# Cross-attention inside a fused transformer block: the low part of 32 rows moved by transfers, softmax divisions and a diagonal on ScalarE, a batch's deviations taken in one piece

## The chip, the cores and the metric

The kernel runs on one core of one Trainium2 chip. The metric is the device time of one execution in microseconds, a median of several runs. The engines work on queues of their own and meet by semaphores: TensorE (PE; PEld is its weight load), VectorE (DVE), ScalarE (ACT), GpSimd (POOL) and SyncE (SP), which here issues every DMA.

## The reference, cut to what matters

The program computes a block of three parts with residuals; the change is in the first.

```python
x = x + xattn(ctx_768, layernorm(x))      # 8 batches: 1601 context rows of 192, 64 latents of 256, 4 heads of 64
x = x + rwkv_mixer(layernorm(x))
x = x + experts(layernorm(x))

# xattn
xn = (ctx - mean) * rsqrt(var + 1e-5) * g + b
k, v = split(concat([xn @ Wkv.T, latents @ Wlkv.T]))
attn = softmax(where(mask, scale * rmsnorm(q) @ rmsnorm(k).T, -max))     # 64 queries, 1601 + 64 keys, per head
out  = (attn @ v) @ Wo.T + bo
```

## The kernel before, in words

A batch is 13 tiles of context rows (12 of 128 and one of 65). Two tiles make a group; 7 groups make a batch (`NG` = 7; the last group, g = 6, has the one tile of 65 rows), 56 groups the whole attention. One loop over u = 0 to 69 stands in every engine's program, with its own selection of steps; group u is worked on in round u, and its exponentials and value sums come 11 rounds later (`SUM`), its shift by the maximum 9 rounds later (`SHIFT`), while the statistics of the context rows run 12 groups ahead (`LEAD`). Every queue runs strictly in the order in which the steps are written, and each step waits for semaphores.

The products with the context are made with float32r operands split into a high and a low part, from a copy of the context that is loaded already turned (`ctxT`, two buffers: channels 0 to 127, and channels 128 to 191 with rows for the deviations and the mask). For group n the tile `xs[n % 3]` holds four blocks: the high part of the first 128 channels (ScalarE, `split_high`, L1108), their low part (POOL, `split_rest`, L472), and two blocks of 96 rows with the high part of the other 64 channels and the extra rows (L1109), under each of which, in partitions 96 to 127, stands the low part of 32 channels (VectorE, `split_side`, L1388, two subtractions of 32x256). TensorE's `keys(n)` makes ten products of 128x512 from it: keys and raw scores of a group in two banks of PSUM.

Then the group goes round two engines. ScalarE squares the keys (`square_keys`, L1126); VectorE sums the squares by head (`key_sums`, L1397) and takes the maximum with a floor (L1400, the tile `kguard`); POOL raises to the power -1/2 (`key_scales`, L483, the tile `kr`, 8 columns); VectorE multiplies the scores by it (`norm_scores`, L1409, from PSUM) and keeps a running maximum (`running_max`, L1422 to L1432). In the order of VectorE's queue a round is: shift of an older group (L1445), key sums, in some rounds `evac_sum`, `evac_latent_out` and `max_diagonal`, `split_side` of group u + 2, statistics of group u + 12 (L1334, L1338), `norm_scores(u)`, `running_max(u)`; in rounds with g = 2 and 3 the shift stands behind the key sums.

POOL's round is `split_rest(u + 2)`, then in g = 2 the second half of the next batch's `context_scales` (L447 to L452: variance plus epsilon, its power -1/2, the floor, the deviation; 7 columns), in g = 4 `sd_low`, then `key_scales(u)`, and in g = 0 behind it the first half (6 columns). The deviations are turned by TensorE (`turn_sd`, g = 3), copied by ScalarE (`evac_sd`) and spread into a row of `ctxT` by two DMAs (`spread_sd`, L338), for which the next batch's first split waits. SP's other loads stand batch by batch.

At a batch's end VectorE divides by the softmax sums: `evac_sum` (L1453 to L1457, in g = 3) makes 1/sum and multiplies the value sums of both head pairs, `evac_latent_out` (L1463, g = 4) the latents' part. `max_diagonal` (L1436, L1437, g = 1) takes the column maxima and writes them on a diagonal, which TensorE spreads over partitions.

Of the kernel before, what the change touches and what calls it, by code (L numbers as in the profile page):

```python
# [22 lines left out]
P = 128  # L23
# [48 lines left out]
def build(nc, a, out):  # L72
    x_dram = a["x"].rearrange("b t d -> (b t) d").rearrange("(i p) d -> p i d", p=P)
    out_dram = out.rearrange("b t d -> (b t) d").rearrange("(i p) d -> p i d", p=P)
    with ExitStack() as ctx:
# [102 lines left out]
        cguard = sb("cguard", [P, 2, FULL + 1])  # L178
        sdT = sb("sdT", [FULL + 1, P])
        sd_part = sb("sd_part", [FULL + 1, 2, P], F32R)  # L180
# [57 lines left out]
        sd_rest = sem("sd_rest"); xs_split = sem("xs_split"); xs_rest = sem("xs_rest"); xs_side = sem("xs_side")  # L238
        k_mm = sem("k_mm"); k_sq = sem("k_sq"); k_ss = sem("k_ss"); k_r = sem("k_r"); s_norm = sem("s_norm"); s_max = sem("s_max")
        ls_mm = sem("ls_mm"); ls_evac = sem("ls_evac")  # L240
        max_ready = sem("max_ready"); maxT_mm = sem("maxT_mm"); max_diag = sem("max_diag"); mbc_mm = sem("mbc_mm"); mbc_evac = sem("mbc_evac")
        shifted = sem("shifted"); exp_done = sem("exp_done")
        y_part = sem("y_part"); y_mm = sem("y_mm"); y_evac = sem("y_evac"); olat_mm = sem("olat_mm"); olat_evac = sem("olat_evac")
# [69 lines left out]
        def _(sp):  # L313
# [8 lines left out]
            def load_turned(b):  # L322

                if b >= 2:
                    sp.wait_ge(xs_rest, NG * (b - 1))
                    sp.wait_ge(xs_side, NG * (b - 1))
                for c in range(2):
                    sp.dma_start(ctxT[b % 2][0:CH[c], c, 0:S], a["p_ctxT"][b][c * P:c * P + CH[c], :]).then_inc(ctxT_in[b % 2], 16)
                if b == 0:
                    sp.wait_ge(mask_ready, 1)  # L330
                sp.dma_start(ctxT[b % 2][MASK_ROW:MASK_ROW + 1, 1, :].rearrange("o (p m) -> o p m", m=MPIECE),
                             mask_flat[b * P // B:(b + 1) * P // B, :]).then_inc(ctxT_in[b % 2], 16)
# [18 lines left out]
            load_turned(0)  # L351
# [3 lines left out]
            for b in range(B):  # L355
                if b + 2 < B:
# [7 lines left out]
                if b + 1 < B:  # L364
                    load_turned(b + 1)
                if b + 2 < B:
# [3 lines left out]
                if b == 0:  # L370
                    for dst, src in (
                        (wo[:], a["t_Wo"].rearrange("(c p) n -> p c n", p=P)),
                        (bo[:], a["L0_xattn_bo"].rearrange("(o d) -> o d", o=1)),
                        (sums[:], a["c_sums"]), (pick[:], a["c_pick"]), (headsel[:], a["c_head"]),
                        (wx0[:], a["t_W_x0"].rearrange("(c p) n -> p c n", p=P)),
# [17 lines left out]
                if b + 1 < B:  # L393
                    spread_sd(b + 1)
# [1406 lines left out]
```

## Time and profile before

| | |
|---|---|
| median of three runs | 522.01 us (521.84 to 523.51) |
| the profiled execution | 520.81 us, of it span 519.0 |
| before the loop over groups | 0 to 46 us |
| the 56 groups | 46 to 324 us |
| rest of the attention, mixer, experts | 324 to 519 us |
| a steady batch of seven groups | 201.0 to 236.2 us |

The span runs from the first to the last instruction. In the chain of waits the profile follows back from the last instruction what released each one; in a timeline a line is a start, a duration, an engine, a source line and the operation, and the bracket at its end tells how long the engine had stood idle before and who ended that. DVE is VectorE, ACT ScalarE.

### The profile page before, as it was taken

How to read it: one execution, taken by the hardware profiler on the slowest of the kernel's cores; microseconds unless marked ns; L12 is line 12 of the kernel's file. 1: busy time of each engine (PE TensorE's matmuls, PEld its weight loads, DVE VectorE, ACT ScalarE, POOL GpSimd, SP SyncE). 2: the span in 40 equal slices, each digit the busy share in tenths (PEclk: the TensorE clock that was granted, in tenths of full speed). 3: DMA queues.
4: the chain of work that ended last, by engine and by line, in shares of the span. 5: the costliest groups of instructions: out<-in, count | busy, mean ns of one | idle time of the engine just before them, and what ended most of it. 6: DMA issues, size and time to landing. Idle time of an engine off the chain costs nothing.

```text
span 519.0 us, 6624 instructions
## 1 busy us (share of the span) xinstructions
PE 431.1 (83%) x2042; PEld 334.5 (64%) x2042; DVE 405.3 (78%) x969; ACT 237.8 (46%) x547; POOL 250.3 (48%) x264
## 2 busy tenths in 40 slices
PE   3786557779799889887998988887997877899996
PEld 0364335567677677675786867774474765678885
DVE  5847799999999999999988896625659556887776
ACT  0238645267466564664654744331233125335551
POOL 5451956658558557576484553001431232445550
PEclk9999988889999999999899999899999988889999
DMA  8605842022141041222200000920000000000001
GB/s 248 179 1 148 237 135 56 2 90 53 51 141 50 3 141 50 76 67 58 90 3 1 1 1 15 406 97 0 0 2 0 1 0 0 1 1 1 0 2 41
DMA packets 23976, 31.80 MB, mean 61 GB/s; under 512 B 2955, under 2 KB 19653, under 8 KB 23941
## 3 DMA queue, kind: packets, MB, share of 16 engines
q1 hardware_dynamic: 23940, 31.38, 19.6%
q8 instruction: 16, 0.26, 0.2%
q14 instruction: 20, 0.16, 0.1%
HBM read 30.69 MB, written 0.52 MB: 60 GB/s over the span
## 4 chain that ended last, share of the span: by engine, by line
DVE 34%; PE 30%; POOL 21%; issue 8%; ACT 4%; DMA 2%; SPq 1%; DVEq 0%; POOLq 0%; ACTq 0%
PE bank L573 29%; POOL kr L483 12%; DVE kss L1397 5%; DVE arena L1409 4%; DVE arena L1445 3%; DVE split_b L1388 3%; POOL crs L448 3%; DVE cst L1334 2%; DVE arena L1604 2%; DVE arena L1618 1%; DVE kguard L1400 1%; POOL split_b L472 1%; DVE big L1319 1%; POOL cguard L449 1%; DMA mask_in<-in_p_mask 1%
## 5 line engine op out<-in xcount | busy, mean ns | idle before, releaser
L573 PE MATMUL bank<-keyq,split_b 128*128 128x512 f32 (+2 forms) x724 | 171.0, 384 | 21.2 <-DVE split_b L1678 6.7
L573 PEld LDWEIGHTS bank<-keyq,split_b 128*128 128x128 f32 (+1 forms) x724 | 124.7, 194 | 51.3 <-issue 18.0
L483 POOL TENSOR_TENSOR kr<-kguard,neg_half 128x8 f32<-128x8 f32 (+1 forms) x56 | 94.4, 1686 | 103.5 <-DVE kguard L1400 103.1
L573 PE MATMUL bank<-arena 128*128 128x193 f32 (+4 forms) x528 | 103.4, 340 | 18.5 <-ACT arena L1133 9.0
L573 PEld LDWEIGHTS bank<-arena 128*128 128x128 f32 (+2 forms) x528 | 86.9, 195 | 31.1 <-issue 13.9
L1126 ACT ACTIVATE arena<-bank 128x512 f32<-128x512 f32 (+1 forms) x56 | 31.5, 563 | 59.9 <-PE bank L573 59.4
L573 PE MATMUL bank<-split_b,keyq 128*128 128x512 f32 x204 | 51.7, 405 | 0.1
L1409 DVE TENSOR_TENSOR arena<-bank,kr 128x512 f32<-128x512 f32 (+1 forms) x56 | 36.1, 645 | 19.3 <-POOL kr L483 19.1
L1388 DVE TENSOR_TENSOR split_b<-arena,split_b 32x256 fp32r<-32x256 f32 (+1 forms) x112 | 48.0, 428 | 2.5
L573 PEld LDWEIGHTS bank<-split_b,keyq 128*128 128x128 f32 x204 | 39.1, 197 | 8.0 <-DVE split_b L1669 0.2
L472 POOL TENSOR_TENSOR split_b<-arena,split_b 128x256 fp32r<-128x256 f32 (+1 forms) x56 | 38.2, 682 | 10.1 <-ACT split_b L1109 10.0
L1119 ACT ACTIVATE arena<-arena,crs 128x192 f32<-128x192 f32 (+1 forms) x104 | 41.4, 443 | 0.0
L1108 ACT ACTIVATE split_b<-arena 128x256 fp32r<-128x256 f32 (+1 forms) x56 | 21.8, 389 | 34.0 <-DMA arena<-sd_part 33.6
L1397 DVE TENSOR_REDUCE kss<-arena 128x8 f32<-128x512 f32 (+1 forms) x56 | 35.8, 640 | 0.3 <-ACT arena L1126 0.2
L1445 DVE TENSOR_TENSOR arena<-arena,side 128x512 f32<-128x512 f32 x48 | 32.6, 685 | 1.5 <-ACT side L1142 1.5
L546 POOL TENSOR_TENSOR keyq<-arena,keyq 128x512 fp32r<-128x512 f32 x17 | 22.9, 1346 | 22.5 <-ACT keyq L1251 22.3
L1334 DVE BATCH_NORM_STATS2 cst<-arena 128x6 f32<-128x192 f32 (+1 forms) x104 | 32.3, 349 | 1.4
L1133 ACT ACTIVATE arena<-arena 128x512 f32<-128x512 f32 x48 | 29.5, 620 | 5.9 <-DVE arena L1445 5.9
L1109 ACT ACTIVATE split_b<-arena 96x512 fp32r<-96x512 f32 (+1 forms) x56 | 32.0, 571 | 0.0
L1688 DVE SCALAR_TENSOR_TENSOR arena<-bank,side,arena 128x256 f32<-128x256 f32 x64 | 27.8, 478 | 0.3 <-PE bank L573 0.3
L550 POOL TENSOR_TENSOR keyq<-arena,keyq 128x256 fp32r<-128x256 f32 x17 | 15.8, 928 | 23.2 <-ACT keyq L1256 23.2
L1288 ACT ACTIVATE split_b<-arena 128x512 fp32r<-128x512 f32 x17 | 10.8, 633 | 30.7 <-DVE arena L1673 16.4
(222 smaller groups left out, 620.5 us busy)
## 6 DMA issues: line engine op xcount, KB each, us to landing
arena<-in_ctx SPq DMA_DIRECT2D x16, 576.0 KB, 4.4
arena<-in_p_ctxT SPq DMA_DIRECT2D x8, 800.5 KB, 6.7
arena<-in_p_ctxT SPq DMA_DIRECT2D x8, 400.2 KB, 7.1
arena<-in_p_experts SPq DMA_DIRECT2D x1, 2688.0 KB, 18.4
arena<-in_p_experts SPq DMA_DIRECT2D x1, 2304.0 KB, 12.2
arena<-in_p_experts SPq DMA_DIRECT2D x1, 1536.0 KB, 6.4
X<-in_x SPq DMA_DIRECT2D x1, 512.0 KB, 3.7
arena<-in_t_Wlkv SPq DMA_DIRECT2D x1, 512.0 KB, 7.0
```

The costliest lines, as they stand in the source:

```text
L472: pool.tensor_tensor(v[:, 1, 0:k], raw[:, 0], v[:, 0, 0:k].bitcast(F32), ALU.subtract).then_inc(xs_rest, 1)
L483: pool.tensor_tensor(kr[0:r, n % 2, 0:k], kg_[0:r, n % 2, 0:k], neg_half[0:r, 0:4 * k].rearrange("p (t h) -> p t h", h=H), ALU.pow).then_i ...
L573: return nc.tensor.matmul(out_, l, r, start=start, stop=stop, skip_group_check=shared)
L1109: A(xs[n % 3][0:96, 2:4, 0:k], ctxT[b % 2][0:96, 1:2, 256 * g:256 * g + k].broadcast_to([96, 2, k]), ACT.Copy).then_inc(xs_split, 1)
L1119: A(xh[b % 4][0:rows(t), t, 0:DC], xh[b % 4][0:rows(t), t, 0:DC], ACT.Copy, scale=crs[0:rows(t), b % 2, t:t + 1])
L1126: A(ksq[n % 2][0:r, 0:k, :], bank[0:r, key_banks(n):key_banks(n) + k, 0:D], ACT.Square).then_inc(k_sq, 1)
L1133: A(v[:, 2 * g:2 * g + 2, :], v[:, 2 * g:2 * g + 2, :], ACT.Exp).then_inc(exp_done, 1)
L1334: last = V.bn_stats(cst[0:rows(t), n % 2, i, :], xh[b % 4][0:rows(t), t, 0:DC])
L1388: last = V.tensor_tensor(v[96:P, 2 + j, 0:k], side_[32 * j:32 * j + 32], v[32 * j:32 * j + 32, 2 + j, 0:k].bitcast(F32), ALU.subtract)
L1397: then(V.tensor_reduce(kss[0:r, n % 2, 0:k].rearrange("p t h -> p (t h)"), ksq[n % 2][0:r, 0:k, :].rearrange("p t (h d) -> p (t h) d", h=H ...
L1409: V.tensor_tensor(sn[b % 2][0:r, 2 * g:2 * g + k, :].rearrange("p t (h q) -> p t h q", h=H), bank[0:r, key_banks(n):key_banks(n) + k, D:2 ...
L1445: V.tensor_tensor(v[:, 2 * g:2 * g + 2, :], v[:, 2 * g:2 * g + 2, :], mbc[:].unsqueeze(1).broadcast_to([P, 2, D]), ALU.subtract).then_inc( ...
```

## The change

The low part of the 32-row pieces is now subtracted for 64 rows at once on POOL, into a tile of its own (`side_low`, two slots), behind `split_rest` in every round. SP moves it with two DMAs a group into partitions 96 to 127 of `xs` (`move_side`); `keys` waits for these transfers. VectorE's `split_side` is gone. ScalarE's second copy becomes a step of its own (`split_small`), with the wait for the deviations, and for the first group of a batch it stands behind the square. The exponentials move to the front of ScalarE's round. The products with 1/sum and the diagonal are scaled copies on ScalarE (`evac_sum`, `evac_latent_out`, both in g = 3, and `max_diagonal` in g = 1); VectorE keeps the reductions and the reciprocal. `context_scales` runs once a batch, 13 columns, in g = 2 ahead of `key_scales`, and without the floor, which `key_sums` now computes from the variance. SP's loads are spread over the rounds.

```diff
+            def move_side(n):
+                k = 256 if n % NG < NG - 1 else TAIL
+                sp.wait_ge(xs_side, n + 1)
+                for j in range(2):
+                    sp.dma_start(xs[n % 3][96:P, 2 + j, 0:k].bitcast(F32), side_low[32 * j:32 * j + 32, n % 2, 0:k].bitcast(F32)).then_inc(side_in[n % 3], 16)
...
+            for u in range(groups):
+                b, g = divmod(u, NG)
+                if u + 2 < groups:
+                    move_side(u + 2)
+                if g == 0 and b + 2 < B:
...
                     load_context(b + 2, 0)
+                if g in (1, 2) and b + 1 < B:
+                    load_turned(b + 1, g - 1)
+                if g == 4 and b + 1 < B:
+                    spread_sd(b + 1)
+                if g == 4 and b + 2 < B:
...
                     load_context(b + 2, 1)
...
-            def context_scales(b, part):
-                pool.wait_ge(caggr, 2 * b + part + 1)
+            def context_scales(b):
+                pool.wait_ge(caggr, 2 * b + 2)
...
+                then(pool.tensor_tensor(crs[:, k], cve[:, k], neg_half[:, 0:FULL + 1], ALU.pow))
...
                 pool.tensor_tensor(v[:, 1, 0:k], raw[:, 0], v[:, 0, 0:k].bitcast(F32), ALU.subtract).then_inc(xs_rest, 1)
+                pool.wait_ge(xs_small, n + 1)
+                if n >= 2:
+                    pool.wait_ge(side_in[(n - 2) % 3], 32 * ((n - 2) // 3 + 1))
+                pool.tensor_tensor(side_low[:, n % 2, 0:k], raw[0:SMALL, 1], v[0:SMALL, 2, 0:k].bitcast(F32), ALU.subtract).then_inc(xs_side, 1)
...
                 if g == 2 and b + 1 < B:
-                    context_scales(b + 1, 1)
+                    context_scales(b + 1)
...
-                if g == 0 and b + 1 < B:
-                    context_scales(b + 1, 0)
...
                 pe.wait_ge(xs_rest, n + 1)
-                pe.wait_ge(xs_side, n + 1)
+                pe.wait_ge(side_in[n % 3], 32 * (n // 3 + 1))
...
+            def max_diagonal(b):
+                act.wait_ge(col_max, b + 1)
+                for pair in range(NPAIR):
+                    last = A(diag[:, pair, :], ident[:], ACT.Copy, scale=qmax[:, pair:pair + 1])
+                last.then_inc(max_diag, 1)
+            def evac_sum(b):
+                act.wait_ge(rl_ready, b + 1)
+                if b:
+                    act.wait_ge(yT_mm, b)
+                for pair in range(NPAIR):
+                    last = A(ysb[:, pair, :], y_bank[:, pair * D:pair * D + ROW], ACT.Copy, scale=rl[:, pair:pair + 1])
+                last.then_inc(y_evac, 1)
...
+                if 0 <= u - SUM < groups:
+                    exponentials(u - SUM)
                 if u + 2 < groups:
                     split_high(u + 2)
+                    if g != 5:
+                        split_small(u + 2)
                 if u < groups:
                     scale_context(u)
-                if 0 <= u - SUM < groups:
-                    exponentials(u - SUM)
                 if u < groups:
                     square_keys(u)
+                if g == 5 and u + 2 < groups:
+                    split_small(u + 2)
...
+                if g == 1 and 1 <= b <= B:
+                    max_diagonal(b - 1)
...
+                if g == 3 and 2 <= b <= B + 1:
+                    evac_sum(b - 2)
+                    evac_latent_out(b - 2)
...
-                if u + 2 < groups:
-                    split_side(u + 2)
```

## Rows read from the trace of the kernel before

**Rows 1.** The page's chain of waits by line: share of the span.
```profile
PE bank L573 29%; POOL kr L483 12%; DVE kss L1397 5%; DVE arena L1409 4%; DVE arena L1445 3%; DVE split_b L1388 3%; POOL crs L448 3%; DVE cst L1334 2%; DVE arena L1604 2%; DVE arena L1618 1%; DVE kguard L1400 1%; POOL split_b L472 1%; DVE big L1319 1%; POOL cguard L449 1%; DMA mask_in<-in_p_mask 1%
```

**Rows 2.** Table by stretch: length; busy PE, PEld, DVE, ACT, POOL (instructions); clock; DMA; GB/s.
```profile
201.00:236.17 35.17, 30.52 (x160) 24.61 (x158) 32.81 (x85) 21.28 (x54) 22.08 (x24) 1.00 0.24 72
```

**Rows 3.** Timeline (start, us, engine, line): `norm_scores` of that batch, g = 2 to 2.
```profile
201.01 0.69 DVE L1409 TENSOR_TENSOR arena<-bank,kr 128x512 f32<-128x512 f32 x1 [0.63 <-POOL kr L483]
...
206.46 0.66 DVE L1409 TENSOR_TENSOR arena<-bank,kr 128x512 f32<-128x512 f32 x1
...
210.99 0.69 DVE L1409 TENSOR_TENSOR arena<-bank,kr 128x512 f32<-128x512 f32 x1
...
215.79 0.69 DVE L1409 TENSOR_TENSOR arena<-bank,kr 128x512 f32<-128x512 f32 x1 [0.16 <-POOL kr L483]
...
220.49 0.39 DVE L1409 TENSOR_TENSOR arena<-bank,kr 65x256 f32<-65x256 f32 x1
...
225.50 0.69 DVE L1409 TENSOR_TENSOR arena<-bank,kr 128x512 f32<-128x512 f32 x1 [0.16 <-POOL kr L483]
...
230.93 0.67 DVE L1409 TENSOR_TENSOR arena<-bank,kr 128x512 f32<-128x512 f32 x1
...
236.17 0.69 DVE L1409 TENSOR_TENSOR arena<-bank,kr 128x512 f32<-128x512 f32 x1 [0.63 <-POOL kr L483]
```

**Rows 4.** Timeline, VectorE in the plain step from 210.99 on.
```profile
211.72 0.69 DVE L1424 TENSOR_TENSOR arena<-arena 128x512 f32<-128x512 f32 x1
212.33 0.69 DVE L1445 TENSOR_TENSOR arena<-arena,side 128x512 f32<-128x512 f32 x1
212.93 0.68 DVE L1397 TENSOR_REDUCE kss<-arena 128x8 f32<-128x512 f32 x1
213.64 0.17 DVE L1400 SCALAR_TENSOR_TENSOR kguard<-kss,cguard 128x8 f32<-128x8 f32 x1
213.84 0.85 DVE L1388 TENSOR_TENSOR split_b<-arena,split_b 32x256 fp32r<-32x256 f32 x2
```

**Rows 5.** Timeline, POOL: `kr` of groups 3, 5, 6 and 1.
```profile
203.31 1.64 POOL L483 TENSOR_TENSOR kr<-kguard,neg_half 128x8 f32<-128x8 f32 x1 [1.63 <-DVE kguard L1400]
...
213.89 1.87 POOL L483 TENSOR_TENSOR kr<-kguard,neg_half 128x8 f32<-128x8 f32 x1 [2.24 <-DVE kguard L1400]
...
218.41 1.23 POOL L483 TENSOR_TENSOR kr<-kguard,neg_half 65x4 f32<-65x4 f32 x1 [1.95 <-DVE kguard L1400]
...
228.81 1.67 POOL L483 TENSOR_TENSOR kr<-kguard,neg_half 128x8 f32<-128x8 f32 x1
```

**Rows 6.** Timeline: POOL's subtraction against VectorE's maximum, in a later batch.
```profile
267.90 0.72 POOL L472 TENSOR_TENSOR split_b<-arena,split_b 128x256 fp32r<-128x256 f32 x1
...
268.06 1.12 DVE L1422 TENSOR_TENSOR arena<-arena 128x512 f32<-128x512 f32 x1
...
268.60 0.69 POOL L447 TENSOR_SCALAR cve<-cmv 128x7 f32<-128x7 f32 x1
```

**Rows 7.** Timeline, POOL: `split_rest` behind a `kr`; a power of 16 columns.
```profile
29.01 2.92 POOL L464 TENSOR_TENSOR qkr<-qkr,neg_half 128x16 f32<-128x16 f32 x1
...
215.72 0.73 POOL L472 TENSOR_TENSOR split_b<-arena,split_b 128x256 fp32r<-128x256 f32 x1
```

**Rows 8.** Timeline, VectorE: the four splits ahead of the loop.
```profile
45.58 2.18 DVE L1388 TENSOR_TENSOR split_b<-arena,split_b 32x256 fp32r<-32x256 f32 x4
```

**Rows 9.** Timeline: the ten products of a group, and a square.
```profile
203.68 0.60 ACT L1126 ACTIVATE arena<-bank 128x512 f32<-128x512 f32 x1 [2.23 <-PE bank L573]
...
205.71 2.55 PE L573 MATMUL bank<-keyq,split_b 128*128 128x512 f32 x10
```

**Rows 10.** Timeline: spreading the deviations, who waits; DMA issues: KB, us to landing.
```profile
205.95 1.66 SPq L338 DMA_DIRECT2D arena<-sd_part  x2
...
208.88 0.42 ACT L1108 ACTIVATE split_b<-arena 128x256 fp32r<-128x256 f32 x1 [4.60 <-DMA arena<-sd_part]
...
arena<-mask_flat SPq DMA_DIRECT2D x8, 6.6 KB, 7.1
```

More of the change, by code:

```diff
@@ L177, in build @@
         csd = sb("csd", [P, FULL + 1])
[L178 removed]
         sdT = sb("sdT", [FULL + 1, P])
+        side_low = sb("side_low", [SMALL, 2, 256], F32R)
         sd_part = sb("sd_part", [FULL + 1, 2, P], F32R)
@@ L354, in _ @@
             spread_sd(0)
-            for b in range(B):
-                if b + 2 < B:
+            move_side(0)
+            move_side(1)
+            for u in range(groups):
[3 more added lines that the diff above has]
+                if g == 0 and b + 2 < B:
                     if b + 2 >= 4:
@@ L1136, in exponentials, with evac_latent_out @@
                     A(lat_tile(b), lat_tile(b), ACT.Exp).then_inc(exp_done, 1)
+            def max_diagonal(b):
[5 more added lines that the diff above has]
+                act.wait_ge(rl_ready, b + 1)
+                if b:
+                    act.wait_ge(yT_mm, b)
+                for pair in range(NPAIR):
+                    last = A(ysb[:, pair, :], y_bank[:, pair * D:pair * D + ROW], ACT.Copy, scale=rl[:, pair:pair + 1])
+                last.then_inc(y_evac, 1)
+            def evac_latent_out(b):
+                act.wait_ge(olat_mm, b + 1)
+                if b:
+                    act.wait_ge(o_mm, b)
+                for pair in range(NPAIR):
+                    last = A(olat[:, pair, :], misc[:, pair * P:(pair + 1) * P], ACT.Copy, scale=rl[:, pair:pair + 1])
+                last.then_inc(olat_evac, 1)
             def evac_max(b):
@@ L1148, in evac_latent_scores @@
                     act.wait_ge(y_mm, b - 3)
-                A(lat_tile(b), spare_bank(b)[lat_rows(b), 0:D], ACT.Copy).then_inc(ls_evac, 1)
+                A(lat_tile(b), spare_bank(b)[lat_rows(b), 0:D], ACT.Copy, scale=DH ** -0.5).then_inc(ls_evac, 1)
             def evac_turned_sum(b):
@@ L1180, in _ @@
             evac_queries()
-            split_high(0)
-            split_high(1)
+            for n in range(2):
+                split_high(n)
+                split_small(n)
             for j in range(4):
@@ L1379, in refold_low_part @@
                 last.then_inc(refold_low, 1)
-            def split_side(n):
-                b, g = divmod(n, NG)
-                dve.wait_ge(xs_split, n + 1)
-                k = 256 if g < NG - 1 else TAIL
-                v, side_ = xs[n % 3], ctxT[b % 2][:, 1, 256 * g:256 * g + k]
-                for j in range(2):
-                    last = V.tensor_tensor(v[96:P, 2 + j, 0:k], side_[32 * j:32 * j + 32], v[32 * j:32 * j + 32, 2 + j, 0:k].bitcast(F32), ALU.subtract)
-                last.then_inc(xs_side, 1)
             def key_sums(n):
@@ L1543, in _ @@
                     evac_sum(b - 2)
-                if g == 4 and 2 <= b <= B + 1:
-                    evac_latent_out(b - 2)
                 if g == 1 and 1 <= b <= B:
```

109 lines of the change are left out of this document (48 added, 61 removed).

## The prediction

> **What bounds the kernel now.** I read the page's chain of waits first: among the engines that are not TensorE the largest entry is POOL's `kr` (L483, the -1/2 power of `key_scales`) with 12%, ahead of every VectorE line [rows 1]. The table by stretch for one steady batch, 35.17 us of seven groups, has VectorE (DVE) busy for 32.81, TensorE for 30.52, POOL for 22.08 and ScalarE (ACT) for 21.28 [rows 2]. So VectorE looks full, and the change takes work from it. The question is whether its time is the bound or only fills waits, and that is read from the order of the steps in the loop.
>
> I call a step g the time up to the start of `norm_scores` for group g; the eight starts of one batch give, for g = 3, 4, 5, 6, 0, 1, 2: 5.45, 4.53, 4.80, 4.70, 5.01, 5.43, 5.24 us, together 35.16 [rows 3]. The mark in brackets on a start tells that VectorE stood idle until POOL's `kr`: so it is for g = 5, 0 and 2. One plain step is a ring of two engines: from 210.99, maximum at 211.72, shift 212.33, key sums 212.93, guard 213.64 [rows 3, 4], `kr` from 213.89 [rows 5], and the next `norm_scores` 0.03 after `kr` ends. That is 0.73 + 0.61 + 0.60 + 0.71 + 0.25 = 2.90, and then `kr`. The 32-partition splits (0.85) and the batch statistics run while `kr` runs. With the 1.64 that `kr` takes where no 32x256 split starts just ahead of it, against 1.87 where one does [rows 5], the ring is 4.57 us without any split. Taking the split away therefore gives a plain step 0.2 us, not 0.9.
>
> **The change part by part.** *Splits off VectorE.* Seven pairs of 0.85 us a batch, 6 us [rows 4], and the two multiplications by 1/sum and the diagonal one. What they are worth is the distance of each start to the end of its `kr`. Group 3: `kr` ends at 203.31 + 1.64 = 204.95, the start is 206.46 [rows 3, 5]; VectorE alone held it, 1.48 us. Group 6: ends 219.64, start 220.49, 0.82. Group 1: ends 230.48, start 230.93, 0.42. Groups 5 and 0: 0.23 each by the shorter `kr`. Group 4: nothing, its 4.53 is the ring without a split already. Group 2 is held by POOL (below). Sum of the gains: 3.2 a batch. Ahead of the loop four splits go, 2.18 us once [rows 8]; there VectorE has statistics queued behind them and the first key sums behind those, so I count nearly all of it, 1.9.
>
> *The low part on POOL.* A `side_low` of 64x256 is added to every group behind `split_rest`, on POOL's queue ahead of `key_scales`. I take 0.72 for it from the 128x256 subtraction on that engine (0.73, [rows 7]): it goes by the elements of a row. POOL has room in a plain step (2.9 us between two `kr`). But its place is bad. `split_rest` starts as `kr` ends (215.72 against 215.76) and takes 0.73, in which VectorE does `norm_scores`, that reads PSUM [rows 5, 7]. The next POOL instruction then runs 216.41 to 217.13, and VectorE's maximum, two SBUF inputs, is due at 216.51. The trace shows such a meeting: POOL's subtraction at 267.90 to 268.62, and the maximum at 268.06 takes 1.12 instead of 0.69, so it worked from 268.49, 0.13 ahead of POOL's end; POOL's next instruction in turn took 0.69 behind the maximum [rows 6]. In a plain step the maximum is then held from 216.51 to 217.00: 0.49. If the maximum came first, the subtraction would meet the shift right behind it, for the same price; only a subtraction that waits till the key sums (one input) would cost nothing. Bounds: 0 and 0.49 a step; I take 0.49, as the row has the same two instructions.
>
> The Trainium skill (SBUF — State Buffer, § Who interferes with whom) states this lock: a VectorE instruction with two SBUF inputs and a POOL instruction that reads SBUF shut each other out, whichever starts second. It also has the lock held for the whole instruction. By that the shift in group 3, which would now fall 0.2 us behind the start of `kr`, would wait for the end of it, 1.2 us more in each of six batches, about 7 us. The trace speaks against that for the power: the second of the two splits from 213.84 on ran beside `kr` (213.89 to 215.76), and the pair still took 0.85 [rows 4, 5]; I go by the row.
>
> *Steps by this.* Group 3 (shift behind the guard): 4.57 - 0.60 + 0.49 = 4.46. Group 4: 4.57 + 0.49 = 5.06. Group 5: between 4.57 and 5.06, because the last split of a batch waits for the deviations' transfer and may come after the maximum: 4.9. Group 6: 4.70 - 0.82 + 0.45 = 4.3. Group 0: 5.01 - 0.23, and the three short maxima of the tail meet both POOL instructions, about +0.75: 5.5. Group 1 (no maximum ahead): 5.43 - 0.42 = 5.0.
>
> *Deviations in one piece.* Before, the first half ran behind `kr` of group 0 and was hidden; now all 13 columns stand ahead of `key_scales` in group 2. The power costs by the column: 8 take 1.64, 16 take 2.92 [rows 5, 7], so 13 take 2.4. From the end of group 1's `kr`: `split_rest` and `side_low` to 1.37, the sum held by the maximum until 2.04 (as in [rows 6]), the power to 4.55, the product to 4.9, `kr` 1.64: 6.6 in all, where before 236.17 - 230.48 = 5.7 [rows 3, 5]. Step 6.6. The guard multiplication that goes (part of that chain) is in it.
>
> Sum of the seven steps: 4.46 + 5.06 + 4.9 + 4.3 + 5.5 + 5.0 + 6.6 = 35.8, against 35.16: +0.6 a batch.
>
> *Work moved to ScalarE.* Six scaled copies a batch, each below the 0.60 of a 128x512 square from PSUM [rows 9], by its width some 0.3: 1.8, at most 3.6, on an engine busy 21.3 of 35.2. Their waits matter more: in group 3 ScalarE now stands until VectorE has the divisors (about 2.9 us behind the start that opens the step), and the exponentials, splits and scaling of its next round are queued behind, with the square of group 4. Four copies of 0.3, three queued pieces that I estimate at a square's 0.6 each, and the square: it ends at 6.5, and VectorE wants it at 4.46 + 0.73 + 0.49 + 0.61 + 0.60 = 6.9. Hidden, by 0.4; if that cover is gone, group 4 pays some tenths, 0.5 at most by the same terms. The diagonal in group 1 holds ScalarE likewise, under POOL's long group 2. The key floor from `cve`, the scale moved to the latent scores and the plain product for `qkg` are the same instructions: 0.
>
> *Transfers on SP.* Two per group behind one wait. The nearest pair, the deviations, took 1.66 to issue from 205.95, and ScalarE could go on at 208.88: 2.9 in all [rows 10]. A group's square is wanted two plain steps and 2.46 behind the `kr` at which its `split_rest` begins, 12.6 us; less 1.4 for the two subtractions and 2.55 + 0.60 for keys and square [rows 9] 8.0 are left. So 2.9 is hidden, and even 7. On SP's queue they stand ahead of context loads and the deviations' transfer; these move by 1 to 2 us, with one place where it shows: group 5 (counted) and the batch's first group (a rival).
>
> *The sum over the kernel.* Start -1.9. Batches 0 and 1 have no shift or divisions for nine groups: losses of the lock and of group 2 against a first half of the deviations that was exposed there: -0.1. Batches 2 to 5: +2.4. Batches 6 and 7: no statistics left to hide, so of the gains only group 3's rest and group 0's, against the same lock: +1.6 and +0.5. The tail, one ScalarE hop on the last batch's path: +0.2. Together +2.7. The profiled execution took 520.81 (span 519.0 and 1.8 around it), 1.2 below the median of 522.01; 520.8 + 2.7 = 523.5 there, and 524.5 on the scale of the median.
>
> **The rivals.** *No meeting on the port* (0.22): if `side_low` waits for the key sums, or does not hold the maximum, the lock's 0.49, 0.49, 0.33, 0.45, 0.75 and 0.5 go: 3.0 a batch over six batches' worth, 18 us: 506. For it: the margin between the two starts is 0.1 us. Against: [rows 6].
>
> *Late transfers at the head of a batch* (0.16), slower. The split of the next batch's group 0 waits for the deviations, and its pair is issued behind a context load. A small transfer behind large ones landed after 7.1 us [rows 10]. By the forecast the pair is asked for 2.7 us after `kr` of group 4; with 1.66 and 7.1 it lands at 11.4, keys and square end at 14.6, wanted at 12.1. It decides from a landing of some 4.6 us on; at 7.1 it costs 2 to 2.5 in each of about five batches: 536.
>
> *VectorE is the bound after all* (0.07): then everything taken from it shows until TensorE's 30.5 of 35.2 holds [rows 2]: 4.6 x 7 = 32 us, 490. The idle marks of rows 3 speak against it. The Trainium skill (Perfetto Trace Analysis, § Optimizing Scalar/DVE Operations) has it that handing work from a saturated VectorE to ScalarE may pay, and warns that POOL shares a port; a batch's idle marks agree with the warning rather than the gain.
>
> **How the numbers follow.** The forecast's own case (0.55) lies between 519 and 530: each step's 0.1 to 0.3 times 40 steps. A measurement here can tell about 0.3%, 1.6 us. Of this case 0.11 is faster by more, 0.19 within, 0.25 slower; with the rivals: faster 0.11 + 0.22 + 0.07 = 0.40, same 0.19, slower 0.25 + 0.16 = 0.41. The range 504 to 534 leaves out the last rival and the far half of the second.
>
> **What would show it.** In the changed profile: VectorE's busy time 60 us lower and its idle time before `norm_scores` far higher; the maxima near 1.15 us instead of 0.69 (right) or unchanged (first rival); group 2's step 6.6 with a power of 2.4; group 3's step near 4.5; first `norm_scores` about 2 us earlier; squares of a batch's first group in time (right) or late behind the transfer (second rival). I am wrong if the maxima are not held, or if the square of group 4 ends the wait in its step.

## The result and the profile after

The changed kernel takes 529.61 us in the median (527.09 to 530.99), the kernel before 522.75: a ratio of 1.0132, 95% interval 1.0095 to 1.0168. So it is slower by about 6.9 us. The profiled execution took 527.09 (the shortest of its four), its span 525.3 (before 519.0), and the 6.3 us between the two spans can be placed stage by stage. Lines of the code after carry other numbers: `kr` is L499, `norm_scores` L1453, `side_low` L488, the exponentials L1152.

| stage | before | changed | difference | forecast |
|---|---|---|---|---|
| start of the first `norm_scores` | 54.58 | 53.60 | -0.98 | -1.9 |
| batches 0 and 1 | 65.48 | 66.56 | +1.08 | -0.1 |
| batches 2 to 5 | 140.74 | 140.90 | +0.16 | +2.4 |
| batch 6 | 35.39 | 37.08 | +1.69 | +1.6 |
| batch 7, to its last `norm_scores` | 26.86 | 27.76 | +0.90 | +0.5 |
| drain: from there to the last `lsum` | 21.83 | 24.73 | +2.90 | +0.2 with the next |
| last `lsum` to the residual addition | 6.85 | 7.21 | +0.36 | |
| mixer and experts | 167.27 | 167.46 | +0.19 | 0 |

In batches 0 and 1 a single step makes the loss: the one of batch 1's group 0 takes 6.33 instead of 4.42, and the other thirteen together 0.8 less than before. The pair of `side_low` transfers for that group is issued behind a context load and three of the mixer's weights and lands 4.4 us after its issue (1.8 in the median over all pairs). TensorE waits for it, and VectorE then for the square. SP's queue, TensorE and VectorE:

```profile
73.92 1.20 SPq L339 DMA_DIRECT2D split_b<-side_low  x2
...
78.82 4.07 PE L586 MATMUL bank<-keyq,split_b 128*128 128x512 f32 x10 [6.67 <-DMA split_b<-side_low]
...
83.56 0.69 DVE L1441 TENSOR_REDUCE kss<-arena 128x8 f32<-128x512 f32 x1 [1.41 <-ACT arena L1145]
```

One steady batch of the changed kernel, the answer to [rows 2] (busy time of each engine in the stretch between two starts of group 3):

```profile
206.23:241.90 35.67, 30.20 (x158) 24.58 (x158) 26.56 (x68) 23.05 (x61) 24.53 (x25) 1.00 0.29 82
```

VectorE went from 32.81 busy to 26.56, POOL from 22.08 to 24.53, and the batch from 35.17 to 35.67. It is the longest of the three between such starts (35.46, 34.80 and 35.67); the kernel before takes 35.15 to 35.19. Over the kernel VectorE's busy time fell from 405.3 to 355.7 and the idle time ahead of `norm_scores` that `kr` ends rose from 19.1 to 58.4. The time taken off VectorE became waiting for POOL.

The eight starts, the answer to [rows 3] (start, duration, and in brackets the idle time before):

```profile
206.23 0.69 DVE L1453 TENSOR_TENSOR arena<-bank,kr 128x512 f32<-128x512 f32 x1
210.93 0.69 DVE L1453 TENSOR_TENSOR arena<-bank,kr 128x512 f32<-128x512 f32 x1 [0.95 <-POOL kr L499]
216.81 0.66 DVE L1453 TENSOR_TENSOR arena<-bank,kr 128x512 f32<-128x512 f32 x1
220.43 0.42 DVE L1453 TENSOR_TENSOR arena<-bank,kr 65x256 f32<-65x256 f32 x1 [0.30 <-POOL kr L499]
225.84 0.69 DVE L1453 TENSOR_TENSOR arena<-bank,kr 128x512 f32<-128x512 f32 x1 [0.94 <-POOL kr L499]
230.63 0.69 DVE L1453 TENSOR_TENSOR arena<-bank,kr 128x512 f32<-128x512 f32 x1 [0.94 <-POOL kr L499]
237.45 0.69 DVE L1453 TENSOR_TENSOR arena<-bank,kr 128x512 f32<-128x512 f32 x1 [2.65 <-POOL kr L499]
241.90 0.69 DVE L1453 TENSOR_TENSOR arena<-bank,kr 128x512 f32<-128x512 f32 x1
```

The steps are 4.70 (group 4), 5.88 (5), 3.62 (6), 5.41 (0), 4.79 (1), 6.82 (2) and 4.45 (3). Two have no bracket of `kr`: group 3, where VectorE alone is the limit, and group 5, where it stood for a load. The timeline of POOL through the steps of groups 2 and 3:

```profile
233.02 2.46 POOL L461 TENSOR_TENSOR crs<-cve,neg_half 128x13 f32<-128x13 f32 x1
235.78 1.64 POOL L499 TENSOR_TENSOR kr<-kguard,neg_half 128x8 f32<-128x8 f32 x1
...
238.07 0.74 POOL L488 TENSOR_TENSOR side_low<-arena,split_b 64x256 fp32r<-64x256 f32 x1
```

and of VectorE, its maximum in group 3's step:

```profile
238.18 1.18 DVE L1468 TENSOR_TENSOR arena<-arena 128x512 f32<-128x512 f32 x1
```

The power of 13 columns stands ahead of `kr` (2.4 was forecast), and the maximum in group 3's step is held by `side_low`: 1.18 instead of 0.69, as in [rows 6]. In the same batch the maxima at 206.96 and 211.66, in the steps of groups 4 and 5, took 0.69.

Group 5's step in the timeline, first SP's queue (its issues):

```profile
203.16 6.32 SPq L339 DMA_DIRECT2D split_b<-side_low  x4
209.53 1.70 SPq L345 DMA_DIRECT2D arena<-sd_part  x2
211.27 0.51 SPq L318 DMA_DIRECT2D arena<-in_ctx  x1
```

then POOL:

```profile
213.15 0.73 POOL L488 TENSOR_TENSOR side_low<-arena,split_b 64x256 fp32r<-64x256 f32 x1 [1.56 <-ACT split_b L1128]
213.98 1.64 POOL L499 TENSOR_TENSOR kr<-kguard,neg_half 128x8 f32<-128x8 f32 x1
```

then VectorE:

```profile
215.99 0.62 DVE L1388 BATCH_NORM_STATS2 cst<-arena 128x6 f32<-128x192 f32 x2 [2.08 <-DMA arena<-in_ctx]
```

The second context load is issued behind the pair of group 6 and the deviations, at 211.27, and VectorE's statistics, which stand ahead of `norm_scores` in its queue, wait 2.08 for it. `kr` had ended at 215.62, so the step pays 216.81 - 215.65 = 1.16 of that.

The drain, the stage that was forecast at nearly nothing. TensorE's timeline before:

```profile
326.16 1.58 PE L573 MATMUL bank<-arena 128*128 128x193 f32 x8
...
331.84 2.41 PE L573 MATMUL bank<-arena 128*128 128x193 f32 x8 [0.59 <-DVE side L1457]
...
346.31 0.63 PE L757 MATMUL bank<-ident,side 128*128 128x128 f32 x4 [0.92 <-DVE side L1463]
```

TensorE after:

```profile
330.78 1.58 PE L586 MATMUL bank<-arena 128*128 128x193 f32 x8 [1.76 <-ACT arena L1152]
...
337.57 2.44 PE L586 MATMUL bank<-arena 128*128 128x193 f32 x8 [1.70 <-ACT arena L1152]
...
352.42 0.63 PE L770 MATMUL bank<-ident,side 128*128 128x128 f32 x4 [1.27 <-ACT side L1179]
```

ScalarE after:

```profile
329.51 0.69 ACT L1161 ACTIVATE side<-ident,qmax 128x128 f32<-128x128 f32 x2 [4.55 <-DVE qmax L1480]
330.11 0.61 ACT L1152 ACTIVATE arena<-arena 128x512 f32<-128x512 f32 x1
...
335.75 0.73 ACT L1170 ACTIVATE side<-bank,rl 128x193 f32<-128x193 f32 x2 [1.94 <-DVE rl L1499]
336.37 0.63 ACT L1179 ACTIVATE side<-bank,rl 128x128 f32<-128x128 f32 x2
336.87 1.17 ACT L1152 ACTIVATE arena<-arena 128x512 f32<-128x512 f32 x2
```

TensorE's three waits grew by 1.76, 1.11 and 0.35, together 3.2 (the third stands behind the last `lsum`, in the next stage). ScalarE stands 4.55 for the column maxima, with an exponential behind them in its queue whose scores were shifted before; TensorE's sums wait for that exponential, and the matmul that spreads the new maximum is queued behind the sums. Then the same again with the divisions. The chain of waits of the changed kernel breaks off within the span (its shares add up to 48%), so it is not set against [rows 1].

### The profile page after: what moved, and what is told of

It is laid out like the page before. It is cut to its first block and busy times, and to the rows that moved or that the text cites. A ratio compares the mean times of both kernels' runs of the same rounds, so it can differ in the third digit from the quotient of the medians.

```text
span 525.3 us, 6731 instructions
## 1 busy us (share of the span) xinstructions
PE 435.5 (83%) x2042; PEld 341.9 (65%) x2042; DVE 355.7 (68%) x833; ACT 250.4 (48%) x595; POOL 272.1 (52%) x280
## 3 DMA queue, kind: packets, MB, share of 16 engines
q1 hardware_dynamic: 29316, 34.67, 21.8%
## 5 line engine op out<-in xcount | busy, mean ns | idle before, releaser
L586 PEld LDWEIGHTS bank<-keyq,split_b 128*128 128x128 f32 (+1 forms) x724 | 126.6, 196 | 53.4 <-issue 18.5
L499 POOL TENSOR_TENSOR kr<-kguard,neg_half 128x8 f32<-128x8 f32 (+1 forms) x56 | 87.4, 1560 | 72.7 <-DVE kguard L1444 72.2
L586 PEld LDWEIGHTS bank<-arena 128*128 128x128 f32 (+2 forms) x528 | 88.3, 197 | 34.0 <-ACT arena L1152 22.8
L1453 DVE TENSOR_TENSOR arena<-bank,kr 128x512 f32<-128x512 f32 (+1 forms) x56 | 36.4, 650 | 58.7 <-POOL kr L499 58.4
L488 POOL TENSOR_TENSOR side_low<-arena,split_b 64x256 fp32r<-64x256 f32 (+1 forms) x56 | 44.1, 787 | 8.6 <-ACT split_b L1128 8.5
L1152 ACT ACTIVATE arena<-arena 128x512 f32<-128x512 f32 x48 | 29.8, 629 | 2.0 <-DVE arena L1488 1.6
L1468 DVE TENSOR_TENSOR arena<-arena 128x512 f32<-128x512 f32 x32 | 28.0, 875 | 1.1
L453 POOL TENSOR_SCALAR rs<-mv 128x2 f32<-128x2 f32 (+1 forms) x6 | 1.4, 229 | 45.6 <-DVE mv L1366 45.5
```

Source lines behind the costliest of these rows:

```text
L488: pool.tensor_tensor(side_low[:, n % 2, 0:k], raw[0:SMALL, 1], v[0:SMALL, 2, 0:k].bitcast(F32), ALU.subtract).then_inc(xs_side, 1)
L499: pool.tensor_tensor(kr[0:r, n % 2, 0:k], kg_[0:r, n % 2, 0:k], neg_half[0:r, 0:4 * k].rearrange("p (t h) -> p t h", h=H), ALU.pow).then_i ...
L586: return nc.tensor.matmul(out_, l, r, start=start, stop=stop, skip_group_check=shared)
L1152: A(v[:, 2 * g:2 * g + 2, :], v[:, 2 * g:2 * g + 2, :], ACT.Exp).then_inc(exp_done, 1)
L1453: V.tensor_tensor(sn[b % 2][0:r, 2 * g:2 * g + k, :].rearrange("p t (h q) -> p t h q", h=H), bank[0:r, key_banks(n):key_banks(n) + k, D:2 ...
```

## Experiments

"Loop" is the time from the first to the last `norm_scores`, "drain" from there to the last `lsum`, each from the run's own trace; the ratio is to the kernel before, timed on the same chip, with its 95% interval.

| kernel | first | loop | drain | clock in the drain | ratio |
|---|---|---|---|---|---|
| before | 54.58 | 268.47 | 21.83 | 0.92 | 1 |
| before, once more | 56.25 | 268.68 | 20.33 | 1.00 | |
| changed | 53.60 | 272.30 | 24.73 | 0.93 | 1.0132 (1.0095 to 1.0168) |
| changed, once more | 53.61 | 271.69 | 26.08 | 0.80 | 1.0150 (1.0121 to 1.0179) |
| drain's pieces on VectorE | 52.81 | 271.25 | 21.83 | 0.92 | 1.0068 (1.0033 to 1.0102) |
| POOL's added instruction cut | 53.66 | 257.81 | 25.28 | 0.86 | 0.9889 (0.9847 to 0.9931) |
| before, splits cut | 55.07 | 256.28 | 21.76 | 0.92 | 0.9775 (0.9728 to 0.9823) |
| low part back on VectorE | 55.36 | 263.70 | 27.07 | 0.81 | 1.0039 (1.0013 to 1.0065) |
| second context load earlier | 52.86 | 269.01 | 27.15 | 0.81 | 1.0131 (1.0086 to 1.0176) |
| deviations in two pieces | 53.11 | 270.56 | 25.67 | 0.87 | 1.0077 (1.0038 to 1.0116) |
| `side_low` on VectorE | 58.34 | 273.65 | 25.44 | 0.87 | 1.0236 (1.0190 to 1.0282) |
| low part on VectorE, two pieces, drain | 56.31 | 260.51 | 23.08 | 0.85 | 0.9880 (0.9845 to 0.9915) |
| best | 57.54 | 256.76 | 20.33 | 1.00 | 0.9838 (0.9797 to 0.9878) |
| best, start mended | 52.60 | 255.03 | 21.66 | 0.92 | 0.9737 (0.9711 to 0.9763) |

**The drain.**

```diff
-                if g == 1 and 1 <= b <= B:
+                if g == 1 and 1 <= b <= 7:
                     max_diagonal(b - 1)
...
-                if g == 3 and 2 <= b <= B + 1:
+                if g == 3 and 2 <= b <= 6 + 1:
                     evac_sum(b - 2)
                     evac_latent_out(b - 2)
```

These are ScalarE's calls; what they leave out VectorE does, with the multiplications of the kernel before.

> The changed kernel with the last batch's diagonal and the last two batches' divisions back on VectorE; all else as changed. In the changed kernel's trace the stretch from the last norm_scores to the last sum over the softmax (lsum) is 24.73 us, in the kernel before 21.83. Theory: in the drain ScalarE's diagonal and divisions stand ahead of exponentials whose shifted scores are ready long before, and TensorE has the next sums queued behind those exponentials; putting them back gives TensorE's 1.76 and 1.11 back: the stretch falls to about 21.9, and one hop of 0.35 behind it goes too, 3.2 us in all. Rival: the tail is longer because the loop hands over a different fill of the queues; then the stretch stays near 24.7 and the time near the changed kernel's.

The drain is 21.83, to the hundredth that of the kernel before, and the ratio falls by 0.0064, 3.3 us. TensorE's first two waits in this kernel's timeline:

```profile
327.18 1.58 PE L586 MATMUL bank<-arena 128*128 128x193 f32 x8 [0.83 <-ACT arena L1152]
...
332.86 2.21 PE L586 MATMUL bank<-arena 128*128 128x193 f32 x8 [0.59 <-DVE side L1506]
```

Counted from the last `norm_scores`, the first ends 1.76 earlier than in the changed kernel (327.18 - 324.06 = 3.12 against 330.78 - 325.90 = 4.88) and the second 2.87 (8.80 against 11.67), which is 1.76 + 1.11. The theory stands: the order on ScalarE's queue made the drain longer, not what the loop handed over.

**The same two kernels once more, for the clock.** No edit.

> The changed kernel once more, for the clock in its drain. Theory: with the diagonal and the divisions on ScalarE, TensorE stands idle longer there, and the granted clock falls for longer: mean clock of the 21.8 us behind the last norm_scores 0.92 or less, and 24.7 to 27.1 us from the last norm_scores to the last lsum (the five experiments with this drain had 0.77 to 0.84 and 25.3 to 27.2). The loop 271 to 273. Rival: the lower clock belongs to single executions of any kernel and the drain repeats as 24.7.

> The kernel before once more, for its clock: the stretch from the last norm_scores to lsum should be 21.8 again, at a mean clock of 0.92 or more. Open is the stretch of 15 us behind lsum, at full clock in the first trace and at half in most experiments, also in those with the drain on VectorE: if it is at half here too, lsum to the residual addition takes some 10.1 in place of 6.85, and the 3.3 us belong to no part of the change.

The table by stretch for the drain (busy times of PE, PEld, DVE, ACT and POOL, then the granted clock), the kernel before:

```profile
324.93:345.26 20.33, 18.66 (x114) 16.83 (x114) 9.48 (x22) 6.99 (x16) 0.00 (x0) 1.00 0.87 330
```

and the changed one:

```profile
325.30:351.38 26.08, 21.16 (x108) 18.56 (x107) 8.06 (x19) 8.64 (x22) 0.00 (x0) 0.80 0.68 257
```

The changed kernel's drain did not repeat as 24.7, and the kernel before took 20.33 where 21.8 was expected. At a like clock (0.92 and 0.93 in the first pair of traces) the two drains differ by the waits' 2.9. Of the seven drains in the table with the three pieces on ScalarE (24.7 to 27.2), six were granted 0.80 to 0.87; of the seven with them on VectorE (20.3 to 23.1), six were granted 0.92 to 1.00 and one 0.85. So TensorE's longer idle time goes with more of the lower level (1.2 GHz) in most traces, with an exception on either side, and the waits' 2.9 are the smaller end of what the pieces cost. Behind `lsum` the open question is answered: here the kernel before too runs 15 us at 0.66, and takes 9.35 from `lsum` to the addition in place of 6.85. Those 2.5 us belong to no part of the change.

**What the low part costs on POOL, and the splits on VectorE.** `side_low` for 4 columns from the fourth group on, in the changed kernel; the same cut of the two splits, in the kernel before; and the low part undone in the changed kernel.

```diff
+                w = k if n < 3 else 4
-                pool.tensor_tensor(side_low[:, n % 2, 0:k], ...)
+                pool.tensor_tensor(side_low[:, n % 2, 0:w], ...)
```

> The changed kernel with side_low computed for 4 columns only from the fourth group on (the low part of the 64 rows is left stale; this part of the computation is missing); waits and transfers stay whole. It prices POOL's added instruction. Theory: it costs where it holds a maximum (group 3's step 4.45 to 3.97, the latents' maximum 0.95 to 0.42) and in POOL's chain of group 2 (0.7 to 0.9): about 1.9 a batch, some 13 us in all. First rival, the lock as forecast in every step: 3.0 a batch over six batches, 18 us. Second rival: the steps are set by the transfers and loads behind SP, and the instruction costs nothing: under 2 us.

```diff
+                w = k if n < 3 else 4
-                    last = V.tensor_tensor(v[96:P, 2 + j, 0:k], ...)
+                    last = V.tensor_tensor(v[96:P, 2 + j, 0:w], ...)
```

> The kernel before with the low part of the 64 rows computed for 4 columns only from the fourth group on (the rest of it is left stale, so this part of the computation is missing). It measures by itself what taking the splits off VectorE is worth. Theory of the prediction (ring of VectorE and POOL): group 3's step 5.45 to about 4.0, group 6's 4.70 to 3.9, group 1's 5.3 to 4.9, groups 5 and 0 by 0.2, group 4 unchanged: 3.2 a batch in batches 2 to 5, less elsewhere, 14 to 18 us in all. Rival (VectorE is the bound): 0.8 in every step, 6 a batch, some 40 us. The start of the first norm_scores should not move by more than 0.5, as the first three splits stay whole.

```diff
-                pool.tensor_tensor(side_low[...], ...).then_inc(xs_side, 1)
-                    move_side(u + 2)
+                    split_side(u + 2)
-                pe.wait_ge(side_in[n % 3], 32 * (n // 3 + 1))
+                pe.wait_ge(xs_side, n + 1)
```

> The changed kernel with one part undone: the low part is computed by two 32-partition subtractions on VectorE again, straight into its place, without side_low and without SP's transfers; divisions and diagonal on ScalarE, deviations in one piece and the order of the loads stay as changed. Theory: the loop of the changed kernel, 272.3 from the first to the last norm_scores, loses what the added POOL instruction costs (14.5, measured with side_low cut) and gets back what the splits cost on VectorE: 0.85 in group 3's step, 0.2 in those that end with kr, about 1.3 a batch: 264 to 268. The tail stays at 24.7. Rival: VectorE's 6 us a batch come back whole, and the loop is longer than the changed kernel's: over 272.

With `side_low` cut the loop is 14.2 shorter than the mean of the two changed ones (272.0), though the cut instruction still takes 0.20 of its 0.73. Group 3's step is 3.97 instead of 4.45: the maximum there is no longer held (VectorE's timeline, group 3's step).

```profile
195.38 0.69 DVE L1469 TENSOR_TENSOR arena<-arena 128x512 f32<-128x512 f32 x1
```

Group 0's step falls from 5.41 to 4.95, group 2's from 6.81 to 6.29. In groups 4 and 6, where the maximum was not held, nothing much moves (4.70 to 4.58, 3.62 to 3.62).

With the splits cut in the kernel before, the loop is 12.3 shorter; the ring of VectorE and POOL said 14 to 18, VectorE as the bound 40. Both figures were for the whole of the splits, but their cut instructions still take about half of the time. In the table by line, the kernel before and this one:

```profile
L1388 DVE TENSOR_TENSOR split_b<-arena,split_b 32x256 fp32r<-32x256 f32 (+1 forms) x112 | 48.0, 428 | 2.5
...
L1389 DVE TENSOR_TENSOR split_b<-arena,split_b 32x4 fp32r<-32x4 f32 (+1 forms) x112 | 22.7, 202 | 2.5
```

So some 25 us were taken from VectorE, and half of that shows in the loop: nothing in group 4's step (4.53 in both), 0.23 in group 5's, more where VectorE alone held the step. Group 3's step went to 4.89 only (4.0 expected), since VectorE still has the divisions there, and group 6's to 4.28 (3.9), since there the cut pair takes 0.85 beside POOL's power of 65x4, and 0.32 to 0.33 in the other steps (VectorE's timeline):

```profile
177.24 0.85 DVE L1389 TENSOR_TENSOR split_b<-arena,split_b 32x4 fp32r<-32x4 f32 x2
```

In the one of batches 2 to 5 where the pair is no longer there than elsewhere, group 6's step is 3.74.

With the low part undone the loop is 263.7, 8.3 below the changed kernel although VectorE does 47 us of splits again, and 4.9 below the kernel before. So moving the low part alone costs 8.3 in the loop, and the rest of the change (divisions and diagonal on ScalarE, one piece, the other order of loads) gains 4.9 there, which the drain takes back.

**The order on SP, and the pieces.**

```diff
+                if g == 3 and b + 2 < B: ... load_context(b + 2, 1)
                 if g == 4 and b + 1 < B:
                     spread_sd(b + 1)
-                if g == 4 and b + 2 < B: ... load_context(b + 2, 1)
```

> The changed kernel with the second context load of batch b+2 issued in group 3, behind that group's pair, in place of group 4 behind the deviations; some 6 us earlier. Theory: VectorE's 8.5 us of waiting for in_ctx ahead of the statistics go; group 5's step falls from 5.2 to 5.9 us to about 4.7, group 6's rises from 3.6 to about 4.3, since POOL no longer gets ahead: 0.5 a batch, about 2.5 us in all. Rival 1: the load was the whole loss of group 5, 1 us a batch: 5 to 6 us. Rival 2: group 6's step takes all of it back (5.88 + 3.62 against 4.80 + 4.70 before, both 9.50): 0.

The statistics' wait is gone. In the table by line (busy time, mean ns, idle time before and what ended it) the changed kernel has

```profile
L1388 DVE BATCH_NORM_STATS2 cst<-arena 128x6 f32<-128x192 f32 (+1 forms) x104 | 32.0, 346 | 8.6 <-DMA arena<-in_ctx 8.5
```

and this one

```profile
L1388 DVE BATCH_NORM_STATS2 cst<-arena 128x6 f32<-128x192 f32 (+1 forms) x104 | 31.9, 345 | 0.0
```

Group 5's step is 4.57 to 4.91, group 6's 4.13 to 4.16, the loop 3.0 shorter: the first theory. The time did not follow: drain 27.15 in this trace, at a mean clock of 0.81, and a ratio like the changed kernel's, with an interval of 0.45% to each side. Whether the shorter loop brings the lower clock, or these four runs happened to have it, stays open.

```diff
-                    context_scales(b + 1)
+                    context_scales(b + 1, 1)
                 if g == 4 and b + 1 < B:
                     sd_low(b + 1)
                 key_scales(u)
+                if g == 0 and b + 1 < B:
+                    context_scales(b + 1, 0)
```

> The changed kernel with the deviations in two pieces again, six columns behind group 0's key_scales and seven ahead of group 2's. Theory: POOL's chain in group 2 is the step; six columns of power less, by 2.46 us for 13 against 1.64 for 8 about 1.0 us, take group 2's step from 6.82 to about 5.8, group 1's rises by 0.3 at most: 0.7 to 1.0 in each of seven batches, 5 to 7 us. Rival: the other engines use the long step to get ahead, and group 3 or 1 gives it back: under 2 us in all.

Group 2's step falls to 5.51 to 5.81 as expected, but group 1's rises by 0.55 (0.3 at most was expected), and batches 0 and 1 lose 1.9 against the mean of the changed ones: the loop is only 1.4 shorter, as the rival had it. By the ratios the kernel is some 3 to 4 us shorter than the changed one (the median is 525.77, the execution in the trace took 528.72). The first piece, which the kernel before could hide, now has two subtractions behind it and `kr` at their end (POOL's timeline):

```profile
225.21 1.34 POOL L463 TENSOR_TENSOR crs<-cve,neg_half 128x6 f32<-128x6 f32 x1
...
227.76 0.75 POOL L490 TENSOR_TENSOR side_low<-arena,split_b 64x256 fp32r<-64x256 f32 x1
228.62 1.64 POOL L501 TENSOR_TENSOR kr<-kguard,neg_half 128x8 f32<-128x8 f32 x1
```

```diff
-                pool.tensor_tensor(side_low[...], ...)
+                V.tensor_tensor(side_low[...], ...)
```

> The changed kernel with side_low (64x256) on VectorE in place of POOL, at the place in its queue where the split stood; SP's transfers stay. Theory: as with side_low cut (loop 257.8), plus some 0.42 on VectorE, hidden behind kr in all steps but group 3's (3.97 to 4.4) and in part group 6's: 0.5 a batch, so a loop near 261 against 272.3. Rival (the transfers, not POOL's instruction, hold the loop): 270 or more.

A miss: 273.65 instead of 261. The number is the rival's (270 or more), but the transfers by themselves are not the reason: they were whole with `side_low` cut, at 257.8. Batch 0 takes 37.73 instead of 32.59. Group 5's step is 6.5 to 7.2, and the statistics wait 14.2 for the context load (table by line):

```profile
L1384 DVE BATCH_NORM_STATS2 cst<-arena 128x6 f32<-128x192 f32 (+1 forms) x104 | 31.7, 341 | 14.2 <-DMA arena<-in_ctx 14.2
```

The pair that stands ahead of the load on SP now waits for VectorE, and VectorE then for the load. With the load in group 3 (best, below) the same step is 4.57.

**Versions.**

> The kernel with the low part undone (on VectorE, no transfers), and also the deviations in two pieces and the drain's diagonal and divisions on VectorE: so the kernel before with the divisions and the diagonal on ScalarE in the steady loop and the new order of loads. Theory: from the loop of 263.7 group 2's step of 6.12 falls to about 5.2, the others stay: about 258; tail 21.8; with the start of 55.4 the last lsum comes at about 335, against 344.9 in the kernel before: a ratio of 0.980 to 0.985. Rival: the gain of that loop came from the one piece, not from the moves to ScalarE, and two pieces bring the loop back to 268: ratio 1.0.

> Everything that the runs spoke for: side_low on VectorE, the deviations in two pieces, the second context load in group 3, the drain's diagonal and divisions on VectorE. Theory: from the loop of 261 another 3 for the load and 4 for the two pieces (with POOL's added instruction gone, the first piece hides behind kr): 254 to 256 against 268.5 in the kernel before; tail 21.8 as before: 13 to 15 us less than the kernel before, a ratio near 0.973. Rival: TensorE takes over as the bound of a batch (30.5 busy of 35.2 before), steps no longer shorten, ratio 0.985 or more.

> The best so far with its start mended: the first two low parts on POOL as in the changed kernel, and the mixer's weights loaded during batch 2 in place of batch 0, so that they don't stand between the first pairs of SP. Theory: the first norm_scores falls from 57.5 to about 53.6, and batch 0 from 34.7 to about 32: 5 to 6 us less than the best so far, ratio near 0.973. Rival: batch 0 waits for the context loads and not for the weights; then only the start's 3.9 are gained, ratio 0.977.

The first keeps the splits on VectorE and SP's transfers out: loop 260.5, 2.5 more than expected (group 2's step 5.34), still 8.1 below the kernel before. Its ratio is 0.988 where 0.980 to 0.985 was expected (the median is 514.98, the execution in the trace took 520.61). The loop's gain lies where the diagonal and the divisions stood: group 1's step is 4.56 to 4.79 instead of 5.33 to 5.43, group 3's 4.81 instead of 5.45. So the moves to ScalarE seem worth their place in the loop; no run separates them from the new order of loads and of ScalarE's round. The best as first written reached 0.984 where 0.973 was expected: its first `norm_scores` came at 57.54 and batch 0 took 34.74. With the first two low parts on POOL and the mixer's weights out of batch 0 these are 52.60 and 30.21, and the kernel is 2.6% faster than the kernel before. Seven steps' length of its steady loop, in the table by stretch:

```profile
160.78:193.38 32.60, 29.88 (x158) 24.69 (x158) 27.78 (x79) 22.94 (x61) 20.61 (x22) 1.00 0.31 90
```

TensorE is busy for 29.88 of 32.60.

## Why the prediction was right or wrong

**Right in its main argument.** VectorE's time was cover in good part, not the bound. Some 25 us of the splits' 48.0 were cut, and 12.3 came back in the loop. In the changed kernel with `side_low` cut, VectorE is busy for 342.4 instead of 405.3, 62.9 less, and the loop is only 10.8 shorter than the kernel before. The third rival (490), by which all of it shows, is out. In the changed kernel VectorE's busy time fell by 49.6 and not by the 60 that were named: what left its queue had taken 59.3 (splits 48.0, the two multiplications and the diagonal 11.3), and what stayed took longer, the held maxima among it.

**Right on the price of the meeting, wrong on how often.** The held maximum takes 1.17 to 1.18, 0.49 more, and group 3's step gives back 0.48 with the cause cut. But it was charged in every step, and in batches 2 to 5 it falls mostly on the maximum in group 3's step and on the latents' (0.84 to 0.95 instead of 0.42). Elsewhere POOL doesn't come when forecast: its subtraction waits for ScalarE's split or for the deviations (1.56 at 213.15), or it is long through, as in group 6. So group 4's step is 4.70 (5.06 forecast), group 6's 3.62 (4.3; besides the 0.45 of the lock, its `kr` takes 1.00 and not the 1.23 of [rows 5], with no split just ahead of it), group 1's 4.56 to 4.79 (5.0). The first rival was partly true, step by step, and never as a whole.

**The lock and the power.** In group 3's step the shift ran beside the power and was not held. POOL in the changed kernel:

```profile
204.56 1.64 POOL L499 TENSOR_TENSOR kr<-kguard,neg_half 128x8 f32<-128x8 f32 x1 [1.43 <-DVE kguard L1444]
```

VectorE:

```profile
204.67 0.67 DVE L1488 TENSOR_TENSOR arena<-arena,side 128x512 f32<-128x512 f32 x1
```

The Trainium skill (SBUF — State Buffer, § Who interferes with whom) states an exclusive lock, which it has last the whole instruction for VectorE's two-port modes; by that the shift would have waited for the end of `kr`. These two rows disagree, as [rows 4, 5] do; for the subtraction and the maximum it agrees (1.18). The measurement decides, but it does not clear every power. In the kernel before the pair of splits beside the 65x4 power of group 6 took 1.28 instead of 0.85, in each of the seven batches that have a pair there (VectorE):

```profile
218.36 1.28 DVE L1388 TENSOR_TENSOR split_b<-arena,split_b 32x256 fp32r<-32x256 f32 x2
```

Why a pair is held there and not beside the 128x8 power, no run here shows.

**Right: group 2 and group 3.** 6.80 to 6.82 against 6.6 with a power of 2.46 against 2.4; 4.44 to 4.45 against 4.46. Group 0 came at 5.41 to 5.45 against 5.5. Batch 6 has +1.69 against +1.6, but by luck: it was put down to the lock in every step, and +1.94 of it came in group 2's step (7.77 against 5.83), -0.85 in group 1's, and +0.60 in the other five together. The start: -0.98 here, and 56.25 to 53.61 in the second pair, around the -1.9 that was forecast. ScalarE's longer round in groups 3 and 1 is hidden in the loop, as argued: group 4's key sums did not wait for their square.

**Mis-sized: group 5.** 4.9 was forecast, 5.17 to 5.88 came in batches 2 to 5. The prediction said that loads move by 1 to 2 us; this one moved behind two pairs and the deviations, was issued at 211.27 for a use due at 213.9, and ended the wait at 215.99. Group 6 returns about half of it, and 3.0 us over the loop remain, by the experiment.

These errors in the loop cancel, with the +1.08 of batches 0 and 1 (-0.1 was forecast) among them: it is 3.4 longer in the mean of the two traces of each kernel, and the same terms of the forecast add up to 4.4.

**Wrong: the tail.** "One ScalarE hop on the last batch's path: +0.2" is the step that failed. It counted the time of the moved instruction and not the queue behind it. The prediction had named just that mechanism for the loop (exponentials queued behind the waiting divisions) and found it hidden under POOL's steps; in the drain there is no `kr` left to hide it, and TensorE waits for ScalarE three times. With the hop behind it, it costs 3.3 in the first pair of traces. The drain alone is 2.9 longer there and 4.3 in the mean of both pairs (21.1 and 25.4), where the granted clock differs too. Of the 3.6 us between the forecast of +2.7 and the 6.3 found in the first pair it makes 3.1; the start adds 0.9, the stage behind 0.2, and the loop takes 0.6 off. The sum's sign was right, and the time lies in the range, but a forecast with the drain worked out would have stood near +6. (On the scale of the median the prediction's sum gives 524.7, not 524.5: 523.5 and the 1.2 between profile and median.)

**The second rival** (late transfers at the head of a batch) came once, at the head of batch 1, and not in each of about five batches. Its pair landed 4.4 us after its issue, behind a context load as the rival had it and three weights besides, and the square was late by 1.41; that step is 6.33, against 5.41 to 5.45 at the heads of batches 2 to 7, where the pairs were in time. This is the loss of batches 0 and 1. With the second context load issued earlier the step is 5.57, and the square is late by 0.7. Of the 3.8 us for which key sums waited for a square in the whole kernel, the other 2.4 lie mostly in group 2's steps, 0.4 to 0.6 in each. A like wait appeared in group 5's steps, with the context load as the one that is late.

## What to carry to other kernels

Where two engines go round in a ring, take the work from the one whose time ends the step, and look at what the receiving engine holds up by its own waits: here the low part moved from VectorE to POOL and SP made the loop 8.3 us longer, though VectorE had 47 us less to do. When work that waits moves to another in-order queue, list what stands behind it and do the sum once for the steady loop and once for the drain, where the cover is gone. A transfer put on a queue delays every later one there: look up when the next load on it is needed.

## What the runs showed of the hardware beyond that

TensorE behind the drain: in twelve of the fourteen traces, of both kernels, it is granted 0.54 to 0.66 in the 15 us behind the last `lsum` (1.00 in the first trace of either kernel), and `lsum` to the residual addition takes 8.6 to 10.5 instead of 6.9 to 7.2. The lower level (1.2 GHz) starts after the 6.3 us of unbroken sums, in the short waits that follow: a group of four 128x128 transposes there takes 1.09 with the drain's pieces on VectorE (347.32), and still 0.63 in the kernel before once more (346.69), whose next products are slower. What decides between the two no run here shows.

POOL's power goes by the column: 1.34 for 6, 1.51 for 7, 1.64 for 8, 2.46 for 13. VectorE's subtraction goes by the elements of a row: one of 64x256 takes 0.41, the pair of 32x256 0.85.
